# The per-head layer normalisation of an mLSTM block's attention output, on ScalarE or on GpSimd

## The diff under test

Mean and 1/deviation are still made on GpSimd. One more small operation there turns the mean into -mean/deviation. ScalarE then does the subtraction and the scaling with one activation for each head, with the two as bias and scale, in place on `hid`, and GpSimd waits for it before it goes on with gain and skip. For tile 0 the activations stand between `front_mix_prev` and `front_mix_high` in ScalarE's order, for tile 1 between `front_heads` q 0 and `front_kact_high`.

```diff
@@ ScalarE
+            def normalise(b, h, c):
+
+                t = tile_of(b, h, c)
+                act.wait_ge(norm_scaled, t + 1)
+                for i in range(H):
+                    ins = nc.scalar.activation(hid[c][:, i, :], hid[c][:, i, :], ACT.Identity,
+                                               bias=mh_sc[:, 3, i:i + 1], scale=mh_sc[:, 4, i:i + 1])
+                ins.then_inc(normed, 1)
...
                         front_x(kind, b, h + 1, n + 1, (h + 1) % 2)
                         front_mix_prev(kind, b, h + 1, n + 1)
+                    normalise(b, h, 0)
+                    if front:
                         front_mix_high(n + 1)
                     gt_copy(kind, b, h, 0)
                     if front:
                         front_conv(kind, b, h + 1, n + 1)
                         front_conv_high(n + 1)
                         front_ffn(kind, b, h + 1, n + 1)
-                        front_rest(kind, b, h + 1, n + 1)
+                        front_gates_low(kind, b, h + 1, n + 1)
+                        front_gates(kind, b, h + 1)
+                        front_heads(kind, b, h + 1, "q", 0)
+                    normalise(b, h, 1)
+                    if front:
+                        front_late(kind, b, h + 1, n + 1)
                     gt_copy(kind, b, h, 1)
@@ GpSimd
-            TILE_STEPS = 8
+            TILE_STEPS = 6
...
-                nc.gpsimd.tensor_scalar(mean, s, 0.5, 0.0, ALU.mult, ALU.add)
+                nc.gpsimd.tensor_scalar(mean, s, -0.5, 0.0, ALU.mult, ALU.add)
...
                 link(nc.gpsimd.tensor_tensor(rstd, q, minus_half[:], ALU.pow))
-                return link, k, mean, rstd
-
-            def norm(b, h, c, link, k, mean, rstd):
-
-                bc = [T, H, HD]
-                link(nc.gpsimd.tensor_tensor(hid[c][:], hid[c][:], mean.unsqueeze(2).to_broadcast(bc), ALU.subtract))
-                link(nc.gpsimd.tensor_tensor(hid[c][:], hid[c][:], rstd.unsqueeze(2).to_broadcast(bc), ALU.mult))
+                nc.gpsimd.tensor_tensor(mean, mean, rstd, ALU.mult).then_inc(norm_scaled, 1)
+                return link, k
+
+            def norm(b, h, c, link, k):
+
+                pool.wait_ge(normed, tile_of(b, h, c) + 1)
                 flat = hid[c][:].rearrange("p h d -> p (h d)")
                 pool.wait_ge(gain_ready, tile_of(b, h, c) + 1)
                 link(nc.gpsimd.tensor_tensor(flat, flat, sr[c][:], ALU.mult))
```

More of the change, by code:

```diff
@@ L644, in mlstm_rwkv_block @@
         mh_stats_ready = sem("mh_stats_ready")
+        norm_scaled = sem("norm_scaled")
+        normed = sem("normed")
         skip_gated = sem("skip_gated")
@@ L1099, in front_rest, with front_late @@
                 front_heads(kind, b, r, "q", 0)
+                front_late(kind, b, r, n)
+            def front_late(kind, b, r, n):
                 front_kact_high(n)
```

## The computation

```python
h = o * jnp.moveaxis(hs, 0, 1).reshape(Bs, Sl, HID)
hn = _layernorm(h.reshape(Bs, Sl, H, HD), mh_g, mh_b).reshape(Bs, Sl, HID)   # over HD = 64, per head
out = (hn + x_skip) * jax.nn.silu(r_t)
return out @ W_down.T + b_down + x
...
k_act = jnp.square(jax.nn.relu(k))                                            # channel mix
out = r * jnp.einsum('btc,dc->btd', k_act, W_v)
```

## The kernel as it stood

| what | value |
|---|---|
| time, median of 3 runs | 1868.62 us (1868.21 to 1869.37) |
| profiled execution: span | 1865.3 us |
| busy: PE, DVE, POOL, ACT | 1704.0, 1491.5, 1060.6, 738.7 us (91%, 80%, 57%, 40%) |
| PE waits for DVE `mix_k_lo` (L1333) at L728 | 74.2 us in 31 waits, longest 2.9 |
| PE waits for DVE `v_sb` (L1472) at L869 | 52.1 us in 32 waits |
| PE waits for ACT `q_t` (L1092) at L728 | 4.8 us in 10 waits |
| ACT waits for DVE `mix_k` (L1324) at L1041 | 210.3 us in 32 waits |
| granted clock of PE, 898 to 903 us / 903 to 908 us | 0.66 / 1.00 |
| POOL ends `hid` of tile 0 (L1244) / PE starts its transposes (L891) | 949.11 / 949.23 us |
| POOL ends `kact_lo` (L1188) / PE starts ffn_v, one half earlier | 914.02 / 915.99 us |
| a small POOL operation, 128x8 (L1232) | 0.20 us |
| two activations of 128x256 (L1008, `mix_r`) | 0.91 us from start to end, 0.51 each |
| DVE `sk<-sk,sr` at 945.03 us (POOL L1240 running beside it) / at 931.81 us | 1.36 / 0.68 us |

### One profiled run, no edit

One profiled execution on the slowest core, in us unless ns is written; L12 is line 12 of the kernel. 1 busy time (PEld: TensorE's weight loads), 2 busy tenths in 40 slices (PEclk: granted clock), 3 DMA queues, 4 the chain that ended last, 5 costly groups with the idle time before them and its releaser, 6 DMA issues.

```text
span 1865.3 us, 37270 instructions
## 1 busy us (share of the span) xinstructions
PE 1704.0 (91%) x12664; PEld 1529.8 (82%) x12664; DVE 1491.5 (80%) x3301; ACT 738.7 (40%) x1825; POOL 1060.6 (57%) x1382
## 2 busy tenths in 40 slices
PE   7899999899999999999999999989899999999996
PEld 4788888888888888888888888888788888888885
DVE  4687877888887787888888887788888788888784
ACT  3444334444434444434444434444434343434441
POOL 6256455666554656455566554666555556555654
PEclk9999999999999999999999999999999999999998
DMA  7000000000000000000000000000000000000000
GB/s 212 7 10 13 8 6 11 11 8 11 8 6 11 11 8 11 8 6 11 11 10 9 9 6 10 11 8 11 8 6 11 11 11 8 10 5 10 12 4 10
DMA packets 26377, 26.72 MB, mean 14 GB/s; under 512 B 4320, under 2 KB 22624, under 8 KB 26352
## 3 DMA queue, kind: packets, MB, share of 16 engines
q1 hardware_dynamic: 23888, 26.39, 4.5%
q10 hardware_dynamic: 2464, 0.01, 0.1%
HBM read 18.00 MB, written 8.39 MB: 14 GB/s over the span
## 4 chain that ended last, share of the span: by engine, by line
PE 43%; DVE 26%; issue 16%; POOL 10%; ACT 1%; POOLq 0%; DVEq 0%; ACTq 0%
PE ring L728 11%; PE ring L729 9%; PE ring L730 9%; DVE mix_k L1324 5%; PE ring L806 3%; DVE sk L1439 3%; PE ring L808 3%; PE ring L807 3%; POOL mh_sc L1233 3%; DVE dec L1465 3%; DVE mix_r L1324 3%; DVE v_sb L1472 2%; POOL sr L1208 2%; POOL dec L1202 2%; DVE hid L1488 1%
## 5 line engine op out<-in xcount | busy, mean ns | idle before, releaser
L1118 ACT ACTIVATE dec<-sc_ps,cols_aw 128x128 f32<-128x128 f32 x512 | 139.3, 383 | 397.8 <-PE sc_ps L817 397.8
L869 PE MATMUL num_ps<-v_sb,dec 128*128 128x130 f32 x1024 | 128.1, 278 | 52.1 <-DVE v_sb L1472 52.1
L1202 POOL TENSOR_SCALAR_AFFINE_SELECT dec<-dec 128x1024 f32<-128x1024 f32 x64 | 70.3, 1098 | 174.7 <-ACT dec L1118 166.2
L869 PEld LDWEIGHTS num_ps<-v_sb,dec 128*128 128x128 f32 x1024 | 119.2, 191 | 58.2 <-issue 54.2
L1225 POOL TENSOR_TENSOR mh_sc<-mh_st 128x8 f32<-128x8 f32 x64 | 13.6, 213 | 240.5 <-DVE mh_st L1517 240.5
L728 PE MATMUL ring<-xc_hi,wk_hi 128*128 128x256 f32 x512 | 145.9, 285 | 4.8 <-ACT q_t L1092 4.8
L1194 POOL TENSOR_TENSOR base<-base,xa 128x512 f32<-128x512 f32 x32 | 41.1, 1283 | 190.0 <-DVE xa L1404 190.0
L729 PE MATMUL ring<-xc_lo,wk_hi 128*128 128x256 f32 x512 | 142.9, 279 | 0.0
L730 PE MATMUL ring<-xc_hi,wq_lo 128*128 128x256 f32 x512 | 142.7, 279 | 0.0
L730 PE MATMUL ring<-xc_hi,wk_lo 128*128 128x256 f32 x512 | 142.7, 279 | 0.0
L729 PE MATMUL ring<-xc_lo,wq_hi 128*128 128x256 f32 x512 | 142.7, 279 | 0.0
(11 more groups left out here) (268 smaller groups left out, 6364.1 us busy)
## 6 DMA issues: line engine op xcount, KB each, us to landing
xin<-in_L_attn_x_dram SPq DMA_DIRECT2D x32, 256.0 KB, 2.7
out_dram<-base SPq DMA_DIRECT2D x64, 128.0 KB, 1.7
stage<-in_L_attn_W_q_dram SPq DMA_DIRECT2D x1, 1024.0 KB, 7.4
stage<-in_L_attn_W_k_dram SPq DMA_DIRECT2D x1, 1024.0 KB, 10.0
stage<-in_L_attn_W_v_dram SPq DMA_DIRECT2D x1, 1024.0 KB, 7.1
stage<-in_L_attn_W_o_dram SPq DMA_DIRECT2D x1, 1024.0 KB, 9.4
stage<-in_L_attn_W_skip_dram SPq DMA_DIRECT2D x1, 1024.0 KB, 11.5
ul<-in_L_attn_W_up_l_dram SPq DMA_DIRECT2D x1, 512.0 KB, 5.0
```

The source lines that it names most:

```text
L869: mm = pe.matmul(num_ps[:, j // 2, j % 2 * PW:(j % 2 + 1) * PW], dec[:, i, j, :], v_sb[:, at:at + PW], start=False, stop=i == 1, skip_grou ...
L1118: ins = nc.scalar.activation(dec[:, j, i, :], sc_ps[:, j, i * T:(i + 1) * T], ACT.Exp, scale=-1.0, bias=cols_aw[:, c, hd:hd + 1])
L1202: nc.gpsimd.affine_select(out=d, in_=d, compare_op=ALU.is_ge, fill=0.0, base=0, pattern=[[0, H], [1, T]], channel_multiplier=-1).then_inc( ...
```

## Measured

Run time went up by 7.7%.

The changed kernel takes 2013.72 us (median of 4 runs, 2011.47 to 2014.54) against 1868.96 us: a ratio of 1.0775, with an interval from 1.0761 to 1.079. It is 144.8 us slower.

The account below looks back on a forecast made before the run. TensorE, almost back to back, was taken as the bound: 3.1 + 1.6 - 1.4 = 3.3 us per half with the clock drop, 1.7 without, so +102 or +53 over 31 halves; 83 taken, giving 1952 us, between 1900 and 1985.

Parts of the forecast that it names:

- the time of the eight activations: ScalarE, second tile: eight activations of 64 columns estimated at 1.65 us, from pitches of 0.26 (128 columns) and 0.40 (256).
- 0.8 us per half given back by the clock: TensorE: the clock drop behind the shorter wait for mix_k_lo, in half of the halves, would give back 0.8 us.
- Which hand-over breaks: TensorE's FFN value product would wait for kact_lo, made on GpSimd after both tiles' normalisation; slack 2.0 us in one half.
- The length of the wait: TensorE would wait for kact_lo about 3.4 us in one kind of half, 2.9 in the other, mean 3.1.
- The fallen clock behind the new stall: TensorE's matmuls after the kact_lo wait would slow as the granted clock drops, about +1.6 us per half.
- What is given back: Savings of 1.4 us per half: q_t wait 0.2, VectorE multiply 0.4, clock drop behind the mix_k_lo wait 0.8.
- The relief of VectorE: A VectorE multiply no longer stretched beside GpSimd gives back 0.4 us, net of one more small GpSimd operation.
- the first tile's transposes: On TensorE, transposes starting 1.3 us later would only eat into the shorter wait for mix_k_lo.

## Afterwards

### Why the prediction was right in direction and too small in size

**The main cause.** The kernel is 144.8 us slower because TensorE's FFN value product waits for `kact_lo`, which GpSimd makes behind the second tile's normalisation, and that now stands late in ScalarE's fixed order. The wait is 119.2 us in 31 halves (3.85 us each), and the clock of TensorE falls to its lower level behind it in all 31. With the same eight activations put ahead of the gates, this wait was 1.4 us and the time 1881.3 us; with the activations left late, but the three steps to `kact_lo` put ahead of them, the time was 1850.4 us, faster than before the change.

Two terms of the forecast failed: the time of the eight activations, taken as 1.65 us where they took 2.76, and 0.8 us per half given back by the clock, of which nothing came.

**Which hand-over breaks: right.** The prediction named the value product and `kact_lo`, from a slack of 0.2 us in one half and 2.0 in the other. The waits after show just this one as TensorE's longest, and with only the second tile on ScalarE the kernel took 2038.0 us, with only the first 1855.6.

**The length of the wait: too short, 3.1 us forecast and 3.85 measured.** The term that failed is the time of the eight activations. I took 1.65 us from the pitch of others, that is, from start to start: 0.26 us for 128 columns and 0.40 for 256. They took 2.76 us, at a pitch of 0.33 us and 432 ns each. The 128-column ones that I leaned on read one operand per row, these read two, scale and bias. With a constant scale the same instruction took 339 ns, and the eight 2.01 us: 0.75 of the missing 1.1 us is the second operand, and the other 0.36 is that I drew the pitch down too steeply from 256 and 128 columns to 64. The Trainium skill has this in "ScalarE: Activation LUTs", section "What ACT_TABLE_LOAD costs": 186 ns plus 0.833 ns per column, about 93 ns for each per-partition pointer operand, and an overlap of 93 ns back to back. An estimate from that page's figures is 425 ns for one of these and 2.75 us for the eight; the trace agrees, with 432 ns and 2.76 us. Part of the 1.1 us was absorbed in one of the two kinds of half. The forecast had waits of 3.4 and 2.9 us in the two kinds; measured are 3.9 and 3.8. Where I forecast 3.4, the steps on GpSimd behind the activations had taken 6.3 us in the kernel before and now took 5.75 (978.70 to 984.45). In the other kind they had taken 5.75 us all along (908.27 to 914.02), and the wait came out 0.9 us longer than forecast:

```profile
908.27 1.29 POOL L1243 TENSOR_TENSOR hid<-hid,sr 128x512 f32<-128x512 f32 x1
```

**The fallen clock behind the new stall: right in size, but I gave it too little weight.** The prediction put +1.6 us per half on it, and then took 83 us as the sum, some way down from the 102 us with it. In one half the value matmuls took 0.42 us after 3.89 us of idle time, and the granted clock was 0.72 from 984 to 990 us; over all halves the mean value matmul rose from 282 to 382 ns. With the second tile alone on ScalarE, TensorE was busy for 57.7 us longer than before. The clock fell in 36 more places there: 31 behind the wait for `kact_lo` and 5 behind that for `mix_k_lo` (26 against 21). That is 1.6 us each, as forecast. The Trainium skill states in "TensorE: Matmul & The Clock Gate", section "What's actually happening", that the gate has two levels, 1.2 and 2.4 GHz; the matmuls here agree, since their starts came 0.21 us apart at the low level and 0.12 at the full one.

**What is given back: too much.** I took off 1.4 us per half, 43 us in all: 0.6 of waits and 0.8 of the clock. The first tile alone on ScalarE gave 12.6 us. The waits came out near the forecast: those for `v_sb` and `q_t` fell by 26.3 us, the transposes took 6.3 us more than the wait for `mix_k_lo` had been, and 20 us remain, 0.65 per half. But this hides a wrong step. I had the first tile's transposes start 1.3 us later and only shorten the wait for `mix_k_lo`; they replaced it. `hid` of tile 0 was ready 7.6 us after GpSimd's masking of `dec` (953.01 to 960.62), against 5.4 us before (943.70 to 949.11), because ScalarE took up its activations only behind the four that mix, 2.9 us after the scales were ready, and needed 2.76 us for them. The wait for the transposes grew by 80 us, while that of 74 us for `mix_k_lo` vanished. And so the 0.8 us of the clock did not come: the slow stretches, behind `mix_k_lo` in 21 of 31 halves before, stood behind the transposes in 25 of 32 after. The convolution went from 296 to 363 ns while the channel mix's product went from 353 to 282, and with the first tile alone TensorE's busy time was 1704.3 us, as it was before (1704.0).

**The relief of VectorE: right in kind.** The multiply of `sk` by `sr` took 0.68 us in place of 1.36, now that GpSimd was idle beside it, and the two pairs of operations that mix (`mix_r`, `mix_k`) took 0.87 and 0.88 us in place of 1.88 and 2.95. Some of the stretching only moved: `mix_k_lo` and `mix_r_lo`, which now run beside GpSimd, rose from a mean of 0.68 us each to 1.73 and 1.51, and VectorE's busy time fell by 25 us in all. The Trainium skill has the rule in "GPSIMD Engine Reference", section "Specifications": GpSimd's SBUF interfaces are shared with VectorE, and it contends with VectorE instructions that have two SBUF inputs. The trace agrees: 0.68 us alone, 1.36 beside GpSimd. This relief shortened the wait for `v_sb`, which VectorE makes right behind that multiply, from 52.1 to 30.6 us. The mixing, though, was sped up only to wait for other things, since TensorE's conv then began later.

**The sum.** Forecast were 3.1 + 1.6 - 1.4 = 3.3 us per half with the clock drop; measured are 144.8 / 31 = 4.7. The wait was longer by 0.75 us, and the 0.8 us of the clock was not given back; these two make up the gap of 1.4 to within 0.15 us. The forecast of 1952 us (1900 to 1985) had on top of that taken a value between drop (102 us) and no drop (53 us), and the 2013.7 us lie above the range. What stays open is why the two tiles' effects do not quite add up: -12.6 and +169.8 us alone, +144.8 together. Of those 12 us, 8.8 are busy time of TensorE.

### What to carry to other kernels

Moving work from a busy engine to an idle one also moves it into that engine's fixed order. Look for what stands behind the moved work on both engines, and for the slack of each result that leaves from there: here a result with nothing to do with the normalisation, with a slack of 0.2 to 2.0 us, paid for it, and with three instructions put ahead of the activations the kernel was 17 us faster than the one before the change, where it had been 145 slower. Count the per-row operands of small activations before taking a pitch from others, and treat a stall of TensorE as something that moves, along with its clock drop, rather than as something that can be subtracted.

### What the runs showed of the hardware that I had not expected

The clock fell behind shorter idle time than I had thought: in the changed kernel the convolution ran at 0.41 us per matmul behind an idle of 1.97 us, which had another of 0.95 us some 3 us ahead of it. The length of the last wait alone does not tell whether the clock falls. In the kernel before, TensorE waits for `mix_k_lo` once per half, by turns for about 2.8 and 1.92 us. The clock fell behind 12 of the 16 longer waits and behind 9 of the 15 shorter ones; the rows show a wait of 1.92 us with each outcome. A wait of 1.97 us for `hid` was followed by the lower clock in 14 of 16 halves of the changed kernel, and in 2 of 16 with `kact_lo` made ahead of the second tile's activations. Why it falls in one half and not in the other stays open.

The kernel before, two halves:

```profile
954.67 0.38 PE L728 MATMUL ring<-mix_k_hi,fk_hi 128*128 128x256 f32 x1 [1.92 <-DVE mix_k_lo L1333]
...
955.14 0.28 PE L728 MATMUL ring<-mix_k_hi,fk_hi 128*128 128x256 f32 x1
```

```profile
171.95 0.39 PE L728 MATMUL ring<-mix_k_hi,fk_hi 128*128 128x256 f32 x1 [1.92 <-DVE mix_k_lo L1333]
...
172.52 0.42 PE L728 MATMUL ring<-mix_k_hi,fk_hi 128*128 128x256 f32 x1
```

The kernel after:

```profile
955.76 2.05 PE L871 MATMUL num_ps<-v_sb,dec 128*128 128x130 f32 x16 [0.95 <-DVE v_sb L1492]
...
960.67 0.76 PE L893 MATMUL ring<-ident,hid 128*128 128x128 f32 x4 [1.97 <-POOL hid L1264]
...
961.66 0.41 PE L732 MATMUL ring<-xa_t_hi,wc_lo 128*128 128x256 f32 x1
```
